# Moving 48 weight dequantizations from VectorE to GpSimd during attention

**Trace summary.** The page is one execution under the profiler, slowest core; times in us unless marked ns, Lnnn a source line. Parts: engine busy times, 40 slices in busy tenths (PEclk is TensorE's granted clock), DMA queues, the critical chain, the costliest instruction groups (busy, mean ns, idle before and its releaser), DMA issues.

```text
span 1007.3 us, 15460 instructions; the slowest of 8 cores (996.7 to 1007.3 us)
## 1 busy us (share of the span) xinstructions
PE 930.5 (92%) x6430; PEld 430.5 (43%) x6430; DVE 425.3 (42%) x709; ACT 492.1 (49%) x637; POOL 78.4 (8%) x162
## 2 busy tenths in 40 slices
PE   1688979999999999987799999999999999999997
PEld 1464334444544445332244444444444444444443
DVE  3675647575746676556511111000033333333433
ACT  4853768888888888867843433434300010000000
POOL 1431201010100110311000000000000000000000
PEclk9999999999999999998999999999999999999999
DMA  9853968657656858752089999763563414333210
GB/s 230 217 108 65 276 183 267 213 165 230 200 177 200 228 150 248 193 167 85 1 219 284 282 297 291 165 151 106 154 256 136 144 66 157 136 91 118 72 51 35
DMA packets 89622, 171.65 MB, mean 170 GB/s; under 512 B 8416, under 2 KB 45424, under 8 KB 88432
## 3 DMA queue, kind: packets, MB, share of 16 engines
q1 hardware_dynamic: 76768, 152.23, 49.2%
q0 software_dynamic: 12784, 18.43, 9.8%
HBM read 132.41 MB, written 37.76 MB: 169 GB/s over the span
## 4 chain that ended last, share of the span: by engine, by line
PE 75%; ACT 8%; DVE 7%; DMA 6%; issue 3%; POOL 1%; SPq 0%; DVEq 0%; POOLq 0%
PE ps L1182 22%; PE ps L1219 22%; PE ps L1151 9%; PE ps L1024 6%; PE ps L1198 6%; PE ps L1130 5%; PE ps L982 5%; DMA swp<-raw 5%; ACT pb L643 4%; DMA xbuf<-x 2%; DVE raw L769 1%; ACT linv L656 1%; ACT linv L655 1%; ACT xnb L604 1%; POOL swp L529 1%
## 5 line engine op out<-in xcount | busy, mean ns | idle before, releaser
L643 ACT ACTIVATE pb<-ps,negub 128x1024 bf16<-128x1024 f32 (+1 forms) x320 | 298.3, 982 | 76.9 <-PE ps L1130 74.7
L1182 PE MATMUL ps<-xn,w1t 128*128 128x512 bf16 x1024 | 221.2, 379 | 0.0
L677 ACT ACTIVATE yst<-ps,b 128x512 bf16<-128x512 f32 x128 | 88.0, 687 | 131.3 <-PE ps L1182 131.3
L1182 PEld LDWEIGHTS ps<-xn,w1t 128*128 128x128 bf16 x1024 | 100.2, 98 | 120.7
L683 ACT ACTIVATE tf<-tf 128x512 f32<-128x512 f32 x32 | 20.2, 630 | 257.8 <-DVE tf L951 257.8
L1024 PE MATMUL ps<-xn,wqk 128*64 128x512 bf16 x896 | 119.7, 385 | 1.2 <-DVE run L813 0.8
L1219 PE MATMUL ps<-w2a,ybuf 128*128 128x512 bf16 x512 | 115.7, 379 | 0.0
L1219 PE MATMUL ps<-w2b,ybuf 128*128 128x512 bf16 x500 | 113.1, 379 | 0.0
L1130 PE MATMUL ps<-qk,qk 64*128 64x512 bf16 (+3 forms) x640 | 98.7, 359 | 14.2 <-ACT pb L643 13.6
L1151 PE MATMUL ps<-pb,v_tm 128*64 128x512 bf16 (+3 forms) x640 | 91.4, 363 | 11.2 <-DVE o_fm L899 6.1
L1151 PE MATMUL ps<-pb,ones 128*64 128x512 bf16 (+3 forms) x640 | 89.0, 358 | 0.0
(11 more groups left out here) (99 smaller groups left out, 644.5 us busy)
## 6 DMA issues: line engine op xcount, KB each, us to landing
dqi<-fc_q SPq DMA_DIRECT2D x64, 512.0 KB, 6.5
dqs<-fc_scales SPq DMA_DIRECT2D x64, 512.0 KB, 8.2
y_spill<-yst SPq DMA_DIRECT2D x32, 512.0 KB, 6.7
ybuf<-y_spill SPq DMA_DIRECT2D x7, 2048.0 KB, 9.6
w_deq<-dqo SPq DMA_DIRECT2D x48, 256.0 KB, 4.0
xbuf<-x SPq DMA_DIRECT2D x16, 512.0 KB, 7.1
w1t<-w_deq SPq DMA_DIRECT2D x32, 256.0 KB, 7.0
xt<-x SPq DMA_DIRECT2D x16, 512.0 KB, 4.5
```

The costliest lines, as they stand in the source:

```text
L643: w.at(e.activation(fap(pbuf[n_done % 6], [[512, 2], [1, n]], offset=off), fap(ps[i], [[512, 2], [1, n]], offset=off), AF.Exp, bias=bias, ...
L677: w.at(e.activation(yst[f % 3][:, 512 * tg:512 * (tg + 1)], ring[n % 4], AF.Silu, bias=b1[:, f:f + 1]), s_fc1, n + 1).then_inc(s_silu, 1)
L1182: last = e.matmul(ring[n % 4], w1t[f % 4][:, 128 * fc:128 * (fc + 1)], xn[:, S * fc + 512 * tg:S * fc + 512 * (tg + 1)], start=(fc == 0), ...
```

**Old kernel.**

- median of 3 runs: 1009.87 us (1009.5 to 1012.56)
- span of the profiled execution, slowest of 8 cores: 1007.3 us (others from 996.7)
- TensorE busy: 930.5 us (92%)
- ScalarE busy: 492.1 us (49%)
- VectorE busy: 425.3 us (42%)
- Pool busy (nearly all of it issuing transfers): 78.4 us (8%)
- 150 to 230 us, of 80 us: TensorE, VectorE, ScalarE, Pool busy: 76.46, 54.45, 66.07, 8.03 us
- 230 to 310 us, of 80 us: the same: 76.14, 46.18, 67.04, 6.94 us

**Task.**

```
# x: (8, 2048, 1024) float32; 16 heads of 64; F = 4096; groups of 128 rows share a scale
def _dequant(q, scales, g):                      # q int32 in 0..255
    K, N = q.shape
    w = (q.astype(jnp.float32) - 128.0).reshape(K // g, g, N) * scales[:, None, :]
    return w.reshape(K, N)

xn = _layernorm(x)
q, k, v = heads(xn @ Wq), heads(xn @ Wk), heads(xn @ Wv)
q, k = _apply_rope(q), _apply_rope(k)
s = softmax(causal(q @ k.T / 8)) @ v @ Wo        # per head, then the output projection
h = layernorm(xn) * ln_gamma + ln_beta           # inside the feed-forward block
y = silu(h @ _dequant(fc1_q, fc1_scales, 128) + fc1_bias)
z = y @ _dequant(fc2_q, fc2_scales, 128) + fc2_bias
out = x + s * silu(xn + 0.5 * z)
```

**Modification.** Pool gets a function `dequantize` and calls it in the same 48 steps, ahead of the exchanges of a step. It is written as two operations: the int32 piece plus -128 as float32, in place (`dqf` lies on `dqi`), and the product with the scales as bf16. The waits that stood ahead of VectorE's operation move with it. VectorE keeps the last 16 pieces and now waits for all 48 to be done before them.

```diff
+    dqf = [at(f"dqf{i}", 1024, F32, dq_at[i][0]) for i in range(3)]
...
         def gpsimd_prog(e):
...
+            def dequantize(k):
+                i = dq_set(k)
+                w.wait_ge(s_xnb, NT)
+                w.wait_ge(s_T, NT)
+                w.wait_ge(d_wave, 128)
+                if k >= 3:
+                    w.wait_ge(d_dqout[i], 16 * (k // 3))
+                w.at(e.tensor_scalar(dqf[i][:], dqi[i][:], -128.0, None, ALU.add), d_dqin[i], dq_loaded(k)).then_inc(s_dqf, 1)
+                w.at(e.tensor_mul(dqo[i][:], dqf[i][:], dqs[i][:]), s_dqf, k + 1).then_inc(s_dq, 1)
...
+                if s in plan.dq:
+                    dequantize(plan.dq[s])
                 for piece in plan.fill[s]:
                     if piece[0] != "q" or piece[4] < NCH - 1:
                         continue
...
         def vector_prog(e):
...
             def dequantize(k, out):
                 i = dq_set(k)
-                w.wait_ge(s_xnb, NT)
-                w.wait_ge(s_T, NT)
-                w.wait_ge(d_wave, 128)
-                if 3 <= k < N_ATT:
-                    w.wait_ge(d_dqout[i], 16 * (k // 3))
                 w.at(e.scalar_tensor_tensor(out, dqi[i][:], -128.0, dqs[i][:], ALU.add, ALU.mult),
                      d_dqin[i], dq_loaded(k)).then_inc(s_dq, 1)
...
-                    if s in plan.dq:
-                        dequantize(plan.dq[s], dqo[dq_set(plan.dq[s])][:])
                 for piece in plan.fill[s]:
                     filler(piece)
...
             w.wait_ge(s_val, ns)
+            w.wait_ge(s_dq, N_ATT)
             for i in range(16):
                 dequantize(N_ATT + i, w2b[:, 1024 * i:1024 * (i + 1)])
```

More of the change, by code:

```diff
@@ L384, in build_nc @@
         s_sc, s_exp, s_mask, s_val, s_lns, s_li, s_o = (sem(n) for n in ("s_sc", "s_exp", "s_mask", "s_val", "s_lns", "s_li", "s_o"))
-        s_dq, s_hg, s_h, s_fc1, s_silu = (sem(n) for n in ("s_dq", "s_hg", "s_h", "s_fc1", "s_silu"))
+        s_dq, s_dqf, s_hg, s_h, s_fc1, s_silu = (sem(n) for n in ("s_dq", "s_dqf", "s_hg", "s_h", "s_fc1", "s_silu"))
         s_op, s_fc2, s_res, s_z, s_gate, s_gs, s_fin = (sem(n) for n in ("s_op", "s_fc2", "s_res", "s_z", "s_gate", "s_gs", "s_fin"))
```

**Predicted.** TensorE was taken to set the pace between the first and last of the 48 pieces. From 1009.9 us, 5 us of VectorE relief came off and 11 us of hindrance and bursts were added: 1016 us, range 1002 to 1032.

**After the run.** The edit cost 3.9% of the run time.

The kernel became slower: 1051.12 us (median of 4 runs, 1048.88 to 1051.97) against 1009.68 us, 1.0394 times the time before, 95% interval 1.0353 to 1.0434. Executions in a second, slower state, such as one of 1115.1 us at granted clocks of 0.86 to 0.92, are left out of all medians and ratios.

The account below looks back on a forecast made before the run.

Parts of the forecast that it names:

- The direction: Whole kernel: slower by over 0.3% was given chance 0.53, faster by over 0.3% 0.30, within 0.3% 0.17.
- the mechanism named for it: In attention, Pool and DVE (VectorE) block each other when both read SBUF; a mask or rope product waits about 0.8 us.
- 40 us of delays of masks: In attention, 128 causal masks held by Pool's SBUF work at about 0.8 us make 40 us of DVE delays.
- perhaps a quarter, 10 us, reaches TensorE: In attention, of the 40 us of DVE mask delays perhaps a quarter, 10 us, holds TensorE.
- The delays of VectorE's other operations with two inputs: In attention, a rope product meeting Pool's work was said to wait about 0.8 us, like a mask; no separate sum.
- The exchanges behind Pool's work, with the bursts of loads: Pool issues 112 rotary exchanges in order, behind dequantizations and their loads; loads come in bursts beside them: 1 us more.
- The gain of 5 us: In attention, taking 58 us off DVE shortens TensorE's waits behind DVE's in-order work: about 5 us back.
- Pool's price: Pool's two operations per piece take between 2 and 4.3 us; at 3 us Pool works 39% of 370 us.

**Why the prediction was wrong.**

The main cause of the 42 us: while Pool dequantizes, it reads SBUF, and during its whole product (2.36 us) and the first 1.2 us of its other operation VectorE's operations with two inputs in SBUF stand still. The causal masks, which TensorE needs at once, are such operations. With the masks alone turned into writes, attention ended 24.5 us earlier, at 511.2 us instead of 535.7 (493.4 before the change; the end is the start of the last exponential, as a median over the cores). Most of the rest came from the nine pieces (of 48) that fall among the eight rotary exchanges of the last pair of heads, which Pool issues in order: with these dequantized on VectorE again, and the masks as writes, attention ended at 498.0 us and the kernel took 1.0011 times the time before. Most of that part is blocking too: with the nine pieces left on Pool as plain writes (5.0 us each instead of 5.4), attention ended at 500.9 us, so 10.3 of these 13.2 us go with Pool's reads and 2.9 us with Pool being held. The last 4.6 us were not traced to a cause.

- The direction was right, and so was the mechanism named for it, that Pool and VectorE hinder each other in SBUF. The forecast was 1016 us, in a range of 1002 to 1032 us; measured were 1051.12 us, where the kernel before took 1009.68.
- The step that failed most: 40 us of delays of masks were forecast, of which "perhaps a quarter, 10 us, reaches TensorE". The 128 masks went from 36.6 to 75.6 us on the median core, 39 us, but with the masks as writes the end came 24.5 us earlier, nearly two thirds of that. TensorE's waits for masks went from 4.8 to 29.4 us, and to 7.9 us with the masks as writes. A mask stands between an exponential and the product with the values, and little was left to hide its wait; masks were among the waits of TensorE before the change already, which was a sign of it.
- That the 40 us of delay came out so well was luck: the forecast amounts to 50 masks (39% of 128) of 0.8 us each, and about 30 were held, for 1.3 us on average and up to 2.4.
- The delays of VectorE's other operations with two inputs were given no price, although the forecast named the rotary products. On the median core the rotary products went from 63.7 to 84.9 us, the squares from 19.8 to 22.3, the running maxima from 0.4 to 3.0: 26 us. Of these, what falls to the last nine pieces cost 10.3 us, by the two runs above.
- The exchanges behind Pool's work, with the bursts of loads, were put at 1 us. The nine pieces among the last eight exchanges cost 18.5 us in all (last exponential at 517.2 us without them on Pool, 535.7 with them), but only a part of this is late exchanges: in the seventh pair of heads 4.4 us for Pool being held, 5.8 us for blocked rotary products and the like, and 4.9 us for masks, taken away in turn. The forecast averaged over attention; the last pair's exchanges come close together, each with a rotary product and a bound that the next scores wait for.
- The gain of 5 us was wrong: with the 48 pieces dequantized by nobody, the last exponential started at 493.2 us against 493.4. VectorE in order, with 1.2 us operations spread out, had not held TensorE to speak of. The kernel's time was 0.9953 of before (0.9912 to 0.9995), but no part of that lies in attention.
- Pool's price was under-estimated: 2 to 4.3 us for the pair, 5.38 us measured; it was at work 258 of 403 us (64%), not 39%. That did not lengthen the delay of the masks in proportion, as most of the longer operation turned out not to block.
- The Trainium skill's GPSIMD Engine Reference (3.1, Elementwise) gives Pool about twice VectorE's time for two inputs; the trace agrees: the product of a piece with its scales took 2.36 us (median) on Pool, where VectorE's single operation on piece and scales had taken 1.216 us.
- The Trainium skill's SBUF — State Buffer (Who interferes with whom) says that a VectorE instruction with two SBUF inputs contends with a GpSimd instruction that reads SBUF, and not with one that only writes it. The trace agrees: masks took 588 ns on average beside reading operations and 288 ns beside memsets. The condition of two inputs, which the forecast left out, counts: the scaling, which has one of its inputs in PSUM, took 681 ns beside reading operations and 682 before.

**What to carry to other kernels.**

Before moving work from VectorE to Pool, look at which of VectorE's operations read two inputs from SBUF while Pool would read, and whether the bottleneck engine waits for those: here a relief of 58 us on VectorE was worth 0.2 us, and the masks it was to make room for were held for 39 us, of which 24.5 reached the end. Ask what else stands in Pool's own order: exchanges that others wait for, behind 5.4 us of arithmetic, started up to 3.8 us after their data, where 0.5 to 0.8 us had been usual. Where Pool must do such work, the pieces beside a tight chain are the dear ones (9 of 48 pieces, 18.5 of 42.3 us) and are the first to be given back.

**What was not expected of the hardware.**

The blocking is sharper than a slowdown, and not the same for the two operations. Over the eight cores of the kernel after, 130 masks began within Pool's two-input product. The 122 that had more than 0.3 us of it before them all ended 0.15 us after its end, whatever was left of it; the other eight began in its last 0.02 us and ended 1.15 us after it, held by the operation that followed. Even a maximum over two pairs of numbers, 0.15 us before the change, took 1.99 us when it met a product. Of Pool's one-input operation (2.78 us at the median) only the beginning blocks: the 72 masks that began in its first microsecond ended 1.18 to 1.23 us after its start, and the 172 that began 1.2 us or more after it and ended within it took 0.284 us on average, 0.294 at most. The Trainium skill's SBUF — State Buffer (SBUF: two separate sides) has the shared pair of ports held for the whole of an instruction; the trace differs for the one-input operation, as these masks ran undisturbed in its later part.

It goes the other way too: 118 of Pool's 768 operations on all cores took over 0.1 us longer than the median of their kind (the product up to 4.07 us), and each of the 118 began while a VectorE operation with two SBUF inputs was running.

TensorE's granted clock fell more often. Within attention it stood at the lower of its two levels (1.2 of 2.4 GHz) for 41.0 us on the median core, before for 11.9 us; most of it in the seventh pair of heads (10.2 us, before 1.7) and the eighth (20.5 us, before 10.2). On the profiled core the clock fell at 453.5 us, when TensorE had stood still since 450.3 us, and stayed low for 10.2 us; eight matmuls of the same form took 0.86 us at 432.75 us and 1.71 us at 458.93 us. TensorE worked at the lower level for 33.6 us, before for 11.2 us, so at most half of the increase, about 11 us of the loss, is the clock's (an estimate). That the waits brought the clock down is likely from this order of events, but no run changed the clock alone.

Pool's one-input operation on int32 (2.78 us for 128x1024) is dearer than its product of two float32 inputs (2.36 us), and a memset of the same size takes 0.95 us, as float32 or as bf16. The first feed-forward product, whose instructions are the same in all these kernels, took between 218.5 and 235 us on different cores. On two cores of the run with the masks as writes (232 us each) the granted clock was 0.94 from 512 to 737 us and TensorE was busy throughout; what lengthened it elsewhere was not tried.
